# Row gathers released in groups of six, six and five slots in a graph and feed-forward kernel

### What does this kernel compute?

```python
# graph layer, feat = layernorm(x)
def _typed_pass(feat, W, bias, src_idx, dst_idx, etypes, norm_per_edge, n):
    proj = jnp.einsum('ni,rio->rno', feat, W)          # W: 16 x 256 x 256
    m = proj[etypes, src_idx] + bias
    m = m * norm_per_edge[:, None]
    return segment_sum(m, dst_idx, num_segments=n)
...
norm_f = _inv_degree(dst, n)[dst]
m_forward = _typed_pass(feat, Wf, forward_bias, src, dst, etypes, norm_f, n)
norm_b = _inv_degree(src, n)[src]
m_backward = _typed_pass(feat, Wb, backward_bias, dst, src, etypes, norm_b, n)
s = feat @ loop_weight
x = x + (s + s + self_bias) + m_forward + m_backward
# feed-forward layer on top-k rows of layernorm(x), k = half of the rows, less one:
# z = layernorm(x); x = x + z, and at the chosen rows also + weight * (gelu(z @ w1 + b1) @ w2 + b2)
```

### Which lines change?

Each half pass is cut into groups of 6, 6 and 5 slots. GpSimd waits for the last slot of a group to be free, raises `gather_go` once, and then issues the gathers of the group with nothing between them. The gathers, their order, slots and semaphores stay, as do all other engines.

```diff
+    SLOT_GROUPS = ((0, 6), (6, 12), (12, HALF))
...
             def gather(table, i):
 
-                for t in range(TILES):
-                    half, s = t // HALF, t % HALF
-
-                    pool.wait_ge(S["mm_done"], TILES * i + t + 1)
-                    if s == 0:
-
-                        pool.wait_ge(S["half_ready"], 2 * i + half + 1)
-
-                    pool.sem_inc(S["gather_go"], 1)
-                    g.indirect_dma_start(grow[:, s, 0:D], None, table,
-                                         bass.IndirectOffsetOnAxis(rows_i[:, half, s:s + 1], 0)).then_inc(gathered[s], 16)
+                for half in range(2):
+                    for start, stop in SLOT_GROUPS:
+                        pool.wait_ge(S["mm_done"], TILES * i + half * HALF + stop)
+                        if start == 0:
+
+                            pool.wait_ge(S["half_ready"], 2 * i + half + 1)
+
+                        pool.sem_inc(S["gather_go"], 1)
+                        for s in range(start, stop):
+                            g.indirect_dma_start(grow[:, s, 0:D], None, table,
+                                                 bass.IndirectOffsetOnAxis(rows_i[:, half, s:s + 1], 0)).then_inc(gathered[s], 16)
```

### What did one profiled run look like?

One profiled execution on the slowest core, in us unless ns is written; L12 is line 12 of the kernel. 1 busy time (PEld: TensorE's weight loads), 2 busy tenths in 40 slices (PEclk: granted clock), 3 DMA queues, 4 the chain that ended last, 5 costly groups with the idle time before them and its releaser, 6 DMA issues.

```text
span 5541.3 us, 69193 instructions
## 1 busy us (share of the span) xinstructions
PE 4689.9 (85%) x11956; PEld 2352.0 (42%) x11956; DVE 2872.8 (52%) x6547; ACT 2121.5 (38%) x4933; POOL 3306.4 (60%) x3350
## 2 busy tenths in 40 slices
PE   5999988877777777777776899999889998987899
PEld 3444444444444444444443333333333343433566
DVE  6899836665555555666534433333333333333652
ACT  2344444444444444444444333333333333332621
POOL 0000037777777777777776777777777777776000
PEclk9999999899999999998998655555555555555899
DMA  5333344444444444444556333333333333335000
GB/s 162 143 151 149 149 169 150 143 145 142 144 142 149 150 151 151 145 145 137 173 163 141 104 105 105 105 105 104 105 105 104 105 104 105 105 104 97 1 27 20
DMA packets 223409, 679.03 MB, mean 123 GB/s; under 512 B 59669, under 2 KB 90963, under 8 KB 198218
## 3 DMA queue, kind: packets, MB, share of 16 engines
q0 software_dynamic: 159936, 436.95, 28.3%
q1 hardware_dynamic: 63370, 241.11, 11.4%
HBM read 463.02 MB, written 214.80 MB: 122 GB/s over the span
## 4 chain that ended last, share of the span: by engine, by line
PE 35%; POOL 29%; DMA 16%; issue 12%; DVE 3%; POOLq 2%; SPq 1%; DVEq 1%; ACT 1%; ACTq 0%
POOL g_mem L335 29%; PE bank L1081 17%; DMA g_mem<-table_f,rows_i 12%; PE bank L1131 11%; DMA g_mem<-table_b,rows_i 3%; PE bank L1216 3%; PE bank L1203 3%; DVE acc_mem L846 1%; POOLq L329 1%; POOLq L334 1%; SPq L231 1%; PE bank L1073 1%; DVEq L836 0%; PE bank L1142 0%; DMA w_mem<-in_wb 0%
## 5 line engine op out<-in xcount | busy, mean ns | idle before, releaser
L1131 PE MATMUL bank<-g_mem,oh_mem 128*128 128x257 f32 x6664 | 2862.6, 538 | 727.8 <-DMA g_mem<-table_f,rows_i 426.5
L846 DVE TENSOR_TENSOR acc_mem<-bank,acc_mem 128x257 f32 x3332 | 1417.3, 425 | 2238.9 <-PE bank L1131 1994.6
L335 POOL DMA_INDIRECT g_mem<-table_f,rows_i x1666 | 1720.5, 1033 | 1135.7 <-DVE loc_f L820 627.1
L1131 PEld LDWEIGHTS bank<-g_mem,oh_mem 128*128 128x128 f32 x6664 | 1390.4, 246 | 2311.2 <-DVE acc_mem L846 1437.8
L335 POOL DMA_INDIRECT g_mem<-table_b,rows_i x1666 | 1583.5, 950 | 528.7 <-issue 473.5
L386 ACT ACTIVATE oh_mem<-iota_f,loc_f 128x128 f32<-128x128 f32 x3332 | 993.9, 387 | 1602.4 <-DVE loc_f L820 1602.3
L1081 PE MATMUL bank<-w_mem,xts 128*128 128x512 f32 x3136 | 1490.0, 616 | 30.8 <-ACT stage L403 19.1
L403 ACT ACTIVATE stage<-bank 128x512 f32<-128x512 f32 x784 | 462.7, 595 | 1450.3 <-PE bank L1081 1426.1
L1081 PEld LDWEIGHTS bank<-w_mem,xts 128*128 128x128 f32 x3136 | 613.2, 199 | 615.0 <-issue 558.3
L389 ACT ACTIVATE oh_mem<-oh_mem 128x2176 f32<-128x2176 f32 x196 | 395.4, 2017 | 6.2
L671 DVE TENSOR_TENSOR h_mem<-h_mem 128x1024 f32<-128x1024 f32 x226 | 274.1, 1219 | 0.0
(11 more groups left out here) (177 smaller groups left out, 1436.9 us busy)
## 6 DMA issues: line engine op xcount, KB each, us to landing
table_f<-stage SPq DMA_DIRECT2D x98, 1024.0 KB, 3.9
table_b<-stage SPq DMA_DIRECT2D x98, 1024.0 KB, 4.4
g_mem<-table_f,rows_i POOLq DMA_INDIRECT x1666, 3.0
g_mem<-table_b,rows_i POOLq DMA_INDIRECT x1666, 2.7
out<-h_mem SPq DMA_DIRECT2D x48, 128.0 KB, 1.7
h_mem<-in_x SPq DMA_DIRECT2D x1, 4352.0 KB
w_mem<-in_wf SPq DMA_DIRECT2D x2, 2048.0 KB, 25.9
w_mem<-in_wb SPq DMA_DIRECT2D x2, 2048.0 KB, 13.6
```

Of the source, the lines that this page charges most:

```text
L335: g.indirect_dma_start(grow[:, s, 0:D], None, table, bass.IndirectOffsetOnAxis(rows_i[:, half, s:s + 1], 0)).then_inc(gathered[s], 16)
L846: v.tensor_tensor(to, ring[t % 4][:, 0:D + 1], to, ALU.add).then_inc(S["added"], 1)
L1131: te.matmul(ring[t % 4][:, 0:D + 1], onehot[:, half, s, :], grow[:, s, :], start=True, stop=True).then_inc(S["mm_done"], 1)
```

### How fast was the old version?

| what | value |
| --- | --- |
| measured time | 5532.52 us median of 3 (5530.9 to 5536.88) |
| profiled execution, span | 5541.3 us |
| TensorE (PE) busy | 4689.9 us, 85% |
| GpSimd (POOL) busy | 3306.4 us, 60% |
| VectorE (DVE) busy | 2872.8 us, 52% |
| ScalarE (ACT) busy | 2121.5 us, 38% |
| chain that ended last | PE 35%, POOL 29%, DMA 16%, issue 12%, DVE 3%, POOLq 2% |
| gathers, line 335 | 1,666 from `table_f`, 1,666 from `table_b` |

### What was predicted before the run?

The prediction took GpSimd's gathers to set the pace, with TensorE next at 1.135 us a tile. Savings of 140 us in the second stage and 110 us in the first gave 5,285 us, range 5,170 to 5,400 us.

### Faster or slower?

Run time stayed within half a per cent, up by 0.15%.

The changed kernel takes 5544.39 us (median of 15 runs, 5537.14 to 5553.6) against 5535.96 us (15 runs, 5527.08 to 5547.01) for the kernel before, on the same chip: a ratio of 1.0015, with an interval of 1.0009 to 1.0022. It is 8.4 us slower where 250 us less had been forecast.

What follows compares the result with a forecast made beforehand.

Steps and rivals of the forecast that it cites:

- GpSimd sets the pace of the gather stages: Both gather stages: GpSimd's gathers set the pace, 1.255 us apart in the second stage and 1.337 us in the first.
- The wait and the increment take 0.11 us on the path ahead of each gather, and the 0.19 us after them stays: Gap before 28 of 34 gathers a pass: 0.11 us goes, 0.19 us stays; 151 us saved in each stage.
- allowances: Deductions from 151 us a stage, including 10 to 20 us for unevenness: 140 us counted in the second, 110 in the first.
- The group wait is met without cost, but for a few us in the first stage: Wait for a group's last slot: already met in the second stage, costing a few us now and then in the first.
- The gathers of the first stage are further apart because TensorE sometimes holds them up: First stage: gathers are 1.337 us apart because TensorE also projects there and sometimes delays them.
- TensorE at 1.135 us a tile is the next limit: Second stage: TensorE needs 1.135 us a tile, just below the new gather period of 1.165 us; 10 to 20 us lost.
- the slower case: First stage: group wait lets TensorE run dry, 7 us a pass lost against 3 won per stage; about 5,570 us, slower 0.04.
- the likely case: Both stages: 140 us saved in the second and 110 in the first, 5,285 us; faster by over 0.2% given 0.93.
- the fast case: Back-to-back gathers: the 0.19 us also shrinks and TensorE's clock then rises; the time falls towards 5,150 us.
- serial reading of the chain: Gap between gathers: 0.11 us for wait and increment, then 0.19 us before the gather starts, together the 0.30 us.

### Why was the prediction wrong?

**GpSimd sets the pace of the gather stages: right.** With 64 rows per gather in place of 128 the instruction was 46 ns shorter (903 ns), the two gather stages together 143 us shorter, where 46 ns for each of 3,332 gathers would be 153 us, and the kernel took 5376.52 us in place of 5535.82 us (one run). With half the bytes per row it was 944 ns and the kernel took 5527.94 us (one run), so it is the instruction on GpSimd that counts, not the data.

**The wait and the increment take 0.11 us on the path ahead of each gather, and the 0.19 us after them stays: wrong, and this is the step that failed.** It was worth 302 us over both stages before allowances. The gap between gathers is 0.30 us whatever the sequencer does in it. With the waits and increments gone it is 0.30 us, with four waits per gather in place of one it is 0.30 us, and the latter kernel took 5534.38 us against 5535.82 us. The main cause of the missing gain is that the sequencer works far ahead of the gathers: in the kernel before, an increment of the second stage is made 15.25 us (median) before its own gather starts, with 12 further gathers already dispatched. Where nothing holds it up, it dispatches one gather each 0.633 us, wait and increment included, while GpSimd needs 1.25 us for one. The pieces that the chain puts between two gathers were worked for a gather some 12 places later and merely fell into that gap in time. The trace of before had a sign of this: at the start of each half pass a second wait stood in the gap, the "issue" piece behind it was 0.11 us and not 0.19 us, and the gather was no later.

**The group wait is met without cost, but for a few us in the first stage: right in the middle of the stages, wrong at their heads.** In the changed kernel the median group is released 10.9 us before its first gather starts in the second stage and 11.9 us in the first. That reserve covers the unevenness of TensorE. It doesn't cover the heads of the stages, where TensorE stands still (17.28 us at the second) while all slots fill: GpSimd then waits for six free slots and not for one, 6.76 and 3.45 us, 8.0 us more than the kernel before loses there. The kernel took 8.4 us more. With single waits in the first pass of each stage and groups in all others it took 5537.54 us, level with the kernel before (ratio 1.0002, interval 0.9993 to 1.0011). So this is the cause of the small loss, as far as intervals that overlap a little can show it (that of the changed kernel is 1.0009 to 1.0022).

**The gathers of the first stage are further apart because TensorE sometimes holds them up: wrong.** They were 1.338 us apart against 1.256 us in the second stage, 0.083 us more, or 137 us over the stage. All of GpSimd's waits for TensorE there, beyond the gap of 0.30 us, come to 1.1 us. The gather instructions themselves were longer: 328 of 1,666 took more than 1.0 us, 140 us over the usual 0.949 us together. So the 39.6 us of gathers that the prediction set against TensorE's 35 us in a pass of the first stage took the pace of the second stage; with the stretched gathers they are 45.5 us in the kernel before.

**TensorE at 1.135 us a tile is the next limit: not reached, and the reading was too strict.** The figure was busy time at a granted clock of 0.55, near the lower of its two levels (1.2 and 2.4 GHz). When the gathers did come sooner (1.21 us apart, with 64 rows each), TensorE kept pace at a granted clock of 0.72, waiting for rows between tiles.

**The ways to another outcome.** The time came out on the slower side, but not by TensorE running dry in every pass, 7 us each, as the slower case had it; it was two waits in the whole kernel, as far as shown. The range of 5,170 to 5,400 us missed it by 144 us, because both the likely case and the fast case started from the same serial reading of the chain.

### What carries over to other kernels?

Before you count a wait or an increment as time on an engine's path, ask whose it is: set the nth increment beside the nth instruction. If it lies several instructions ahead, as here with 15.25 us, removing it buys nothing; what shortens the instruction itself does (46 ns less per gather made the two stages 143 us shorter). Look at the durations of the instructions, too, before a slower pace is put down to waits. A gap of the same length with different contents (here 0.30 us with one wait and with two) is a fixed gap. And a coarser wait for free slots costs nothing while the dispatched work outlasts it; look for its price where the consumer stands still, at the heads of loops and stages.

### What did the runs show of the hardware?

- GpSimd's gather instructions stood 12 deep behind the running one, so that an increment on its sequencer comes 15.25 us before its own gather in the second stage of this kernel. After a true stall the way is short but not free: at 3055.999 us the increment of the held-up group was made, and its gather started at 3056.772 us, 0.77 us later.
- An indirect gather of 128 rows of 1 KB takes GpSimd 0.949 us plus a gap of 0.30 us. Half the rows make it 0.903 us and half the bytes 0.944 us, with the same gap: by the line through 64 and 128 rows, an estimate, some 0.86 us of it (0.903 - 0.046) don't depend on the number of rows.
- In the first stage 328 of 1,666 gathers took more than 1.0 us and 140 us more than the rest in all (up to 2.77 us for one); in the second stage only 14 did. With half the bytes per row it was still 140 us, so the gathers' own bytes aren't the cause. In the trace the long ones lie beside VectorE's work: while the first stage runs, VectorE still sorts the edges for the backward direction (lines 665 to 751, above all 665, 666 and 671). All 328 long gathers overlap a VectorE instruction of more than 0.4 us that neither reads nor writes a `bank`, most often line 671; of the 960 gathers that overlap none, the longest took 0.963 us, though the backward table is being stored in that stage. Of the 14 of the second stage 10 stand at its head, beside the folding of the sums. In the first stage, where such a VectorE instruction was already running when the gather started, 315 of 404 gathers were long; where it started later, 13 of 302. A gather of usual length, a long one and the VectorE instruction beside the long one:

```profile
1584.88 0.95 POOL L335 DMA_INDIRECT g_mem<-table_f,rows_i  x1 [0.30 <-issue]
1586.14 2.00 POOL L335 DMA_INDIRECT g_mem<-table_f,rows_i  x1 [0.30 <-issue]
1586.10 1.22 DVE L671 TENSOR_TENSOR h_mem<-h_mem 128x1024 f32<-128x1024 f32 x1
```

No run took the sort out of the stage, so that it is the cause is likely from the trace but not shown.
